# Both masked copies of the turned probabilities made by the VectorE, straight from the PSUM bank

**Profile.** The page is one execution under the profiler, slowest core; times in us unless marked ns, Lnnn a source line. Parts: engine busy times, 40 slices in busy tenths (PEclk is TensorE's granted clock), DMA queues, the critical chain, the costliest instruction groups (busy, mean ns, idle before and its releaser), DMA issues.

```text
span 932.9 us, 19309 instructions
## 1 busy us (share of the span) xinstructions
PE 866.2 (93%) x6700; PEld 584.5 (63%) x6724; DVE 736.3 (79%) x2243; ACT 556.7 (60%) x1695; POOL 428.2 (46%) x493
## 2 busy tenths in 40 slices
PE   4879999999999999999999999977789999889997
PEld 4757777777777777777777777745545444334443
DVE  5566778778778888878887987875668888799998
ACT  3445656665565666656666665655467433279983
POOL 2036865875875776686586677654400000000001
PEclk9899999999999999999999999987879999999999
DMA  9400030130231230122032030025256765759983
GB/s 312 162 1 2 25 124 25 58 136 24 70 113 47 69 127 22 48 80 96 31 103 91 24 114 2 13 93 213 58 170 235 240 232 208 262 168 366 349 275 113
DMA packets 49041, 114.24 MB, mean 122 GB/s; under 512 B 7601, under 2 KB 7601, under 8 KB 47921
## 3 DMA queue, kind: packets, MB, share of 16 engines
q1 hardware_dynamic: 48944, 113.01, 35.3%
HBM read 77.87 MB, written 35.13 MB: 121 GB/s over the span
## 4 chain that ended last, share of the span: by engine, by line
PE 58%; DVE 23%; issue 10%; ACT 6%; POOL 1%; DMA 1%; DVEq 0%; ACTq 0%
PE banks L688 20%; PE banks L889 12%; PE banks L916 9%; PE banks L787 5%; PE banks L776 4%; PE banks L806 4%; ACT probs L967 4%; DVE neg_max L1225 3%; DVE banks L1212 3%; DVE pT L1234 3%; PE banks L728 3%; DVE banks L1220 2%; DVE res_stats L1199 1%; PE banks L813 1%; DVE stats L1154 1%
## 5 line engine op out<-in xcount | busy, mean ns | idle before, releaser
L626 POOL TENSOR_TENSOR pT<-pT,sides_T 128x512 f32<-128x512 f32 x128 | 165.7, 1294 | 133.7 <-ACT pT L977 132.4
L967 ACT ACTIVATE probs<-banks,neg_max 128x128 f32<-128x128 f32 x512 | 181.8, 372 | 36.5 <-DVE neg_max L1225 34.0
L635 POOL TENSOR_TENSOR probs<-probs,recip 128x512 f32<-128x512 f32 x128 | 134.4, 1060 | 84.4 <-DVE recip L1230 83.8
L1212 DVE COPY_PREDICATED banks<-below,banks 128x256 f32<-128x256 int32 x256 | 96.5, 423 | 76.0 <-issue 75.5
L977 ACT COPY pT<-banks 128x512 f32<-128x512 f32 x128 | 75.2, 588 | 115.5 <-PE banks L787 115.5
L889 PE MATMUL banks<-xqT,w1T 128*128 128x512 bf16 x498 | 118.0, 385 | 1.7 <-DVE xqT L1379 1.0
L916 PE MATMUL banks<-w2T,hq 128*128 128x512 bf16 x482 | 108.0, 383 | 8.4 <-DVE hq L1461 7.9
L967 ACT ACTIVATION_READ_ACCUMULATOR probs<-banks,neg_max 128x1 f32 x512 | 107.4, 210 | 0.0
L806 PE MATMUL banks<-pT,v 128*32 128x128 f32 x2048 | 85.7, 285 | 22.9 <-DVE pT L1234 22.8
L1225 DVE TENSOR_REDUCE neg_max<-banks 128x2 f32<-128x256 f32 x256 | 95.8, 417 | 0.0
L1234 DVE TENSOR_TENSOR pT<-banks,sides_T 128x512 f32<-128x512 f32 x128 | 87.3, 682 | 5.0 <-ACT pT L977 4.6
(11 more groups left out here) (165 smaller groups left out, 1957.8 us busy)
## 6 DMA issues: line engine op xcount, KB each, us to landing
h_groups<-ring SPq DMA_DIRECT2D x14, 768.0 KB, 3.8
c_nat<-in_ctx SPq DMA_DIRECT2D x8, 1024.0 KB, 7.3
x_rows<-res SPq DMA_DIRECT2D x32, 256.0 KB, 2.0
x_in<-x_rows SPq DMA_DIRECT2D x32, 256.0 KB, 4.0
x_res<-x_rows SPq DMA_DIRECT2D x32, 256.0 KB, 4.7
h_groups<-ring SPq DMA_DIRECT2D x14, 512.0 KB, 2.9
x_nat<-in_x SPq DMA_DIRECT2D x8, 768.0 KB, 5.0
res<-in_x SPq DMA_DIRECT2D x24, 256.0 KB, 3.6
```

The lines of the kernel that those rows point to most:

```text
L626: pool.tensor_tensor(pT[:, 2, :].rearrange("p (h q) -> p h q", h=HG), pT[:, 0, :].rearrange("p (h q) -> p h q", h=HG), sides_T[:, 1, :].un ...
L635: pool.tensor_tensor(probs[:, r, :, :], probs[:, r, :, :], recip[:, r, :].unsqueeze(2).to_broadcast([P, HG, P]), ALU.mult).then_inc(probs_ ...
L967: last = act.activation(probs[:, r, h, :], score_bank[h][:, n * 2 * P:n * 2 * P + P], ACT.Exp, scale=-1.0, bias=neg_max[:, r, h:h + 1], ac ...
L1212: last = dve.copy_predicated(four[:, :, 0, :], below[:, :].bitcast(I32).unsqueeze(1).to_broadcast([P, 2, P]), four[:, :, 1, :])
```

**Timings so far.**

| | before |
|---|---|
| time, median of 3 runs | 933.72 us (932.71 to 935.45) |
| the profiled execution, its time | 934.63 us |
| the profiled execution, its span | 932.9 us |
| PE busy (TensorE matmul) | 866.2 us, 93% |
| DVE busy (VectorE) | 736.3 us, 79% |
| ACT busy (ScalarE) | 556.7 us, 60% |
| POOL busy (GpSimd) | 428.2 us, 46% |

**Task.**

```python
diff = i[None, :] - i[:, None]                 # key index - query index
band = (diff >= -64) & (diff < 64)
scores = jnp.where(band, jnp.einsum('bhqd,bhkd->bhqk', Q, K) * SCALE, NEG)
attn = jax.nn.softmax(scores, axis=-1)
out = jnp.einsum('bhqk,bhkd->bhqd', attn, V)
```

**Modification.** Before, ScalarE copies the turned tile from its PSUM bank into `pT[:, 0]`; VectorE then multiplies the bank by the first side's mask into `pT[:, 1]`, and GpSimd multiplies the copy by the second side's mask into `pT[:, 2]`. After, VectorE does both multiplications from the bank, one behind the other, and waits itself for the turn and for the values product of the unit ahead. The copy and GpSimd's multiplication are gone, with the semaphore `pT_ready`. TensorE's next turn waits for the second side instead of the first.

```diff
-            def second_side(b, u):
-                pool.wait_ge(pT_ready, b * UN + (u + 1))
-                pool.tensor_tensor(pT[:, 2, :].rearrange("p (h q) -> p h q", h=HG),
-                                   pT[:, 0, :].rearrange("p (h q) -> p h q", h=HG),
-                                   sides_T[:, 1, :].unsqueeze(1).to_broadcast([P, HG, P]), ALU.mult).then_inc(pT_second, 1)
...
-                    pe.wait_ge(pT_first, b * UN + u)
+                    pe.wait_ge(pT_second, b * UN + u)
...
-                                       pT[:, 1 + i, cut(h)], start=(i == 0), stop=(i == 1), tile_position=(0, h * DK))
+                                       pT[:, i, cut(h)], start=(i == 0), stop=(i == 1), tile_position=(0, h * DK))
...
-            def take_turned(b, u):
-                if not (isinstance(b, int) and b == 0 and u == 0):
-                    act.wait_ge(values_ready, b * UN + u)
-                act.wait_ge(turned_ready, b * UN + (u + 1))
-                act.copy(pT[:, 0, :], turn_bank).then_inc(pT_ready, 1)
...
-            def first_side(b, u):
-                dve.wait_ge(pT_ready, b * UN + (u + 1))
-                dve.tensor_tensor(pT[:, 1, :].rearrange("p (h q) -> p h q", h=HG),
-                                  turn_bank.rearrange("p (h q) -> p h q", h=HG),
-                                  sides_T[:, 0, :].unsqueeze(1).to_broadcast([P, HG, P]), ALU.mult).then_inc(pT_first, 1)
+            def sides(b, u):
+                dve.wait_ge(turned_ready, b * UN + (u + 1))
+                if b + u > 0:
+                    dve.wait_ge(values_ready, b * UN + u)
+                for i, signal in ((0, pT_first), (1, pT_second)):
+                    dve.tensor_tensor(pT[:, i, :].rearrange("p (h q) -> p h q", h=HG),
+                                      turn_bank.rearrange("p (h q) -> p h q", h=HG),
+                                      sides_T[:, i, :].unsqueeze(1).to_broadcast([P, HG, P]), ALU.mult).then_inc(signal, 1)
```

More of the change, by code:

```diff
@@ L362, in build @@
         turned_ready = sem("turned_ready")
-        pT_ready = sem("pT_ready")
         pT_first = sem("pT_first")
@@ L640, in batch @@
                 for u in range(UN):
-                    if u % 2 == 1:
-                        second_side(b, u)
                     if u + 1 < UN:
@@ L646, in batch @@
                         normalise(b + 1, 0)
-                    if u % 2 == 0:
-                        second_side(b, u)
                     if not last:
@@ L1020, in batch @@
                 for u in range(UN):
-                    take_turned(b, u)
                     for use in small_uses(b, u):
@@ L1313, in batch @@
                         attn_low(b - 1, UN - 1)
-                    first_side(b, u)
+                    sides(b, u)
                     for use in small_uses(b, u):
```

**Estimate beforehand.** In mid-attention TensorE (274.66 of 280 us busy) and VectorE (229.48) set the pace; VectorE's 269 us busy plus 20 idle turn 280 into 289, about 22 us more for 128 units: 955 us, range 937 to 980.

**Outcome.** Run time went up by 1.8%.

The changed kernel takes 951.5 us (median of 4 runs, 949.21 to 954.47) against 934.59 us for the kernel before: a ratio of 1.0185, 95% interval 1.0144 to 1.0226. It is slower by 16.9 us. The spans of the profiled executions are 951.9 and 932.9 us.

The account below looks back on a forecast made before the run.

Parts of the forecast that it names:

- The direction and the sum: Whole kernel: slower by over 0.3% at chance 0.78; in mid-attention 280 us become 269 + 20 = 289.
- The mechanism: Mid-attention: VectorE's added multiplications fit only partly into its 50.5 us idle, costing 9 to 10 us for 58 units.
- The size of the added work: Mid-attention, VectorE: a second multiplication of 681 ns per unit, 39.5 us for 58 units.
- The idle time that stays: Mid-attention, VectorE: some 20 us of its 50.5 us idle time must stay.
- The reason that was given: VectorE-TensorE loop: scores follow the values product, which needs both sides, so later sides delay scores; that wait was 29.8 us.
- The removal: ScalarE's copy and GpSimd's multiplication dropped: can shorten only the exponentials' way to the reciprocal, 7.8 us of VectorE's waiting.
- The other side of the forecast: VectorE's new work falls wholly into its waits, TensorE keeps pace with less idle: near 929 us; faster had chance 0.09.

**Why the prediction was right, and which of its terms were off.**

**The main cause.** The change gives VectorE, already the second fullest engine, one more multiplication in every unit. Putting that multiplication alone into the kernel before, its result read by nobody, made it 954.7 us against 935.23; leaving it out of the changed kernel made that 930.66. So VectorE's time in its ordered list is the price, and not the dropped work or the rerouted waits (VectorE waits for the turn itself, TensorE's next turn for the last side): the kernel without the added multiplication keeps these and lost nothing, and with the unused one no idle time of TensorE ended at that multiplication.

**The direction and the sum.** 955 us was forecast, 951.5 was measured. The forecast was that VectorE's added work would fit only in part into its waits, which would cost 9 to 10 us for the 58 units that 200 to 480 us hold. VectorE makes one reciprocal for each pair of units; from the ninth to the 57th, over 96 units, the kernel before takes 461.57 us (128.41 to 589.98) and the changed one 476.76 us (130.08 to 606.84), so 58 units take 9.2 us more (15.19 x 58 / 96). Over these same 96 units, the busy times of TensorE, its weight loads, VectorE, ScalarE and GpSimd, before and then after:

```profile
128.41:589.98 461.57, 452.54 (x4079) 340.83 (x4080) 375.37 (x1211) 288.07 (x1081) 321.22 (x360) 1.00 0.20 66
130.08:606.84 476.76, 458.69 (x4075) 338.36 (x4072) 424.77 (x1307) 240.58 (x985) 198.10 (x264) 1.00 0.19 64
```

The mechanism held, but two terms of the sum were mis-sized, each by some 10 us for 58 units and in opposite directions. That the number came out so close is in part luck.

- *The size of the added work.* 681 ns for each unit were counted, 39.5 us for 58 units. VectorE's busy time grew by 49.4 us over 96 units (424.77 - 375.37), which is 29.8 us for 58, or 0.51 us for each unit. Two multiplications in a row take 1.28 us in the timeline, since the second starts before the first has ended, so that the second adds 0.60 us; the rest of the difference is not assigned.
- *The idle time that stays.* 20 us were put for it. Over the 96 units VectorE was idle for 86.2 us before (461.57 - 375.37) and for 52.0 us after (476.76 - 424.77), which is 31.4 us for 58 units; 39.1 of the 52.0 us are the wait for scores. The reason that was given holds: starting the scores ahead of the values product, and so not behind the sides, brought the changed kernel to 944.81 us. But it is not the only holder, since with that order the scores' weight loads wait 11.0 us between 200 and 480 us for the exponentials that empty their banks, and VectorE still waits 18.1 us for scores there.

**The removal.** Dropping ScalarE's copy and GpSimd's multiplication was taken for worth nothing beyond VectorE's wait for the exponentials ahead of its reciprocal, 7.8 us between 200 and 480 us. That step was off. By itself the removal hardly touched that wait: with the added multiplication left out of the changed kernel, 7.1 us of it stayed. That kernel was 4.5 us faster than the one before, but only 1.0 us of it came in the 96 units in the middle; in the last sequence it gained 3.6 us, with a mean granted clock of TensorE of 0.87 instead of 0.82. With VectorE loaded the removal is worth more: with the copy and GpSimd's multiplication kept beside VectorE's two sides, the kernel took 961.32 us, some 8 to 10 us above the changed one, and the 96 units in the middle took 483.24 us against 476.76. Over the whole span the two profiled executions differ by 19.0 us (15.2 in the 96 units, 1.7 ahead of them, 2.1 behind), where about 22 were forecast for all 128 units. The other side of the forecast, some 929 us with the pace left to TensorE, is where the kernel ends only if the added multiplication is left out.

**The account.** Unused VectorE time costs 19.5 us; letting the values product wait for VectorE's second side costs 6.6 more; dropping the two other engines' work gives back 8 to 10. These three steps lead from the kernel before to the changed one, so their sum, 16 to 18 us, has to come near the measured 16.9 and does not confirm the single steps. The second is the least sure, since part of it came in the last sequence at a lower granted clock (0.80 against 0.85). The first stands firmest: with the unused multiplication VectorE was busy for 54.4 us more in the 96 units in the middle (429.75 against 375.37), and these took 19.1 us longer (480.64 against 461.57), so some two thirds of the work went into waits that VectorE had anyhow. Where it went differs from one pair of units to the next. In the changed kernel, of the intervals between two reciprocals in the third sequence, one in which VectorE had waited 1.6 us for scores did not grow, and one in which it had been nearly full grew by 1.39 us.

**What to carry to other kernels.**

Before moving work from an idle engine to another, read how full the receiving one is in that stretch, not over the span: VectorE had 79% over the span and 82% in the stretch, but it was idle for less than 10% of the third interval between its reciprocals in the second to the seventh sequence, and that interval grew by 1.06 to 1.39 us for 1.2 us of added work. Idle time of an engine that waits inside a loop with another takes added work only where that wait is; look at it interval by interval. Even there it is no more than a bound, since the other engine may come later too: in the fifth sequence 1.3 us of a wait of 1.5 us stayed. Compare the two kernels over the same units and not over the same microseconds, as the slower one has done less by then. To tell an engine's time from a later delivery, put the work in unused, then let somebody read it.

**What the runs showed of the hardware.**

VectorE and GpSimd got in each other's way. With the copy and GpSimd's multiplication kept beside VectorE's two sides, the timeline of GpSimd and then that of VectorE (start us, us, what) show a tiny VectorE instruction of 128x2 elements that lasts 1.17 us, until GpSimd's multiplication ends at 425.15:

```profile
423.85 1.30 POOL L627 TENSOR_TENSOR pT<-pT,sides_T 128x512 f32<-128x512 f32 x1
```

```profile
424.00 1.17 DVE L1265 TENSOR_SCALAR s_w<-am 128x2 f32<-128x2 f32 x1
```

In the changed kernel, where GpSimd has nothing to do at that place, the same instruction takes its usual time:

```profile
424.16 0.17 DVE L1244 TENSOR_SCALAR s_w<-am 128x2 f32<-128x2 f32 x1
```

In the kernel before, VectorE's instruction began 0.02 to 0.03 us ahead of such a multiplication three times (at 413.50 us against 413.53, for one) and took 0.17 us; above it began 0.15 us behind. So the added VectorE time turned the order round. With the copy and GpSimd's multiplication kept, the instruction took 1.17 us in three of its eight places and 0.69 in one, and the related one of 128x4 elements 0.73; all five end within 0.03 us of the end of a GpSimd instruction. Against 0.17 each that is 4.1 us of VectorE time (3 x 1.00 + 0.52 + 0.56), about half of what the dropping gave; that the kernel got longer by as much is not shown, and the rest of the gain is not assigned.

With the unused multiplication put into the kernel before, the instruction is held too (1.14 to 1.16 us three times). Yet little of its 19.5 us is this: in the 96 units in the middle all instructions that make these scales took 7.03 us against 3.86 before, while VectorE's rounding of the same weights fell from 10.50 to 8.79 us, so that 1.5 us remain of the 19.1 by which these units grew.

The Trainium skill, page "SBUF — State Buffer", section "SBUF: two separate sides", says that VectorE and GpSimd share one pair of ports as an exclusive lock: of a GpSimd instruction and a VectorE instruction in a two-port mode, or with two inputs in SBUF against a GpSimd one that reads SBUF, whichever starts first has the pair for its whole length and the other blocks fully. The rows agree with that order, as VectorE's instruction was short where it came first and ended within 0.03 us of GpSimd's where it came second; in which mode it ran, no row shows.
